# Down weights of a 4-bit gated feed-forward: scales multiplied on VectorE, four buffers for packed weights and scales

**Trace summary.** How to read it: one execution, slowest core, us unless ns; L and a number is a source line. 1 busy time by engine, 2 the same in 40 slices (tenths; PEclk the granted TensorE clock), 3 DMA queues, 4 the chain that set the end, 5 groups by cost and what they waited for, 6 DMA issues and landing times.

```text
span 2525.9 us, 48208 instructions
## 1 busy us (share of the span) xinstructions
PE 2331.9 (92%) x20416; PEld 1279.5 (51%) x20416; DVE 1345.2 (53%) x2028; ACT 855.9 (34%) x1379; POOL 719.5 (28%) x511
## 2 busy tenths in 40 slices
PE   6598969999999997897499999999999999999998
PEld 3254537777777763443144444444444543444443
DVE  5444247666777641656566666666666669200011
ACT  3211105677777672233233323333333222100000
POOL 1432231222222221334333333333333334200000
PEclk9799978999999998999699999999999999899999
DMA  4231132122112201221332332233222375613110
GB/s 167 94 104 63 50 80 85 36 53 52 44 37 52 52 21 43 84 84 59 83 79 55 84 76 76 59 84 76 71 63 72 97 201 125 231 51 123 34 34 34
DMA packets 118199, 193.59 MB, mean 77 GB/s; under 512 B 16160, under 2 KB 83488, under 8 KB 115072
## 3 DMA queue, kind: packets, MB, share of 16 engines
q1 hardware_dynamic: 117984, 190.50, 26.2%
HBM read 139.86 MB, written 50.07 MB: 75 GB/s over the span
## 4 chain that ended last, share of the span: by engine, by line
PE 45%; DVE 3%; DMA 1%; issue 1%; POOL 1%; SPq 0%; ACT 0%; DVEq 0%; POOLq 0%; ACTq 0%
PE d_ps L1213 31%; PE d_ps L1239 14%; DVE d_side L1452 1%; DVE d_side L1450 1%; DVE d_side L1462 1%; DVE region L1467 1%; DMA d_side<-in_down_sz 1%; POOL d_side L1603 0%; DMA d_side<-in_gu_sz 0%; SPq L1135 0%; POOL d_side L1598 0%; POOL d_side L1585 0%; DVE d_side L1400 0%; ACT region L1321 0%; SPq L1108 0%
## 5 line engine op out<-in xcount | busy, mean ns | idle before, releaser
L1213 PE MATMUL d_ps<-region,d_side 128*128 128x512 f16 (+1 forms) x3696 | 800.4, 380 | 30.1 <-DVE d_side L1400 30.1
L1213 PEld LDWEIGHTS d_ps<-region,d_side 128*128 128x128 f16 (+1 forms) x3696 | 370.1, 100 | 460.3 <-DVE d_side L1400 30.5
L1239 PE MATMUL d_ps<-region,d_side 128*128 128x512 f16 (+1 forms) x2112 | 467.0, 384 | 12.2 <-DVE region L1467 12.1
L754 DVE TENSOR_REDUCE b_mpart<-b_m 128x4 f32<-128x512 f32 x576 | 357.3, 685 | 176.2 <-PE b_m L644 176.1
L700 ACT ACTIVATE region<-b_st,k_score 128x512 f32<-128x512 f32 x576 | 349.1, 696 | 88.1 <-PE b_st L631 87.1
L1239 PEld LDWEIGHTS d_ps<-region,d_side 128*128 128x128 f16 (+1 forms) x2112 | 206.5, 98 | 272.5 <-DVE region L1467 21.8
L662 PE MATMUL b_av<-region,held 128*32 128x128 f32 x4608 | 233.7, 275 | 0.0
L662 PE MATMUL b_av<-region,b_ones 128*32 128x128 f32 x4608 | 231.3, 273 | 0.0
L644 PE MATMUL b_m<-b_kst,b_qst 96*128 96x128 f16 x2304 | 230.7, 226 | 0.6 <-DVE b_mpart L754 0.6
L631 PE MATMUL b_st<-b_qst,b_kst 98*128 98x512 f16 x576 | 219.3, 385 | 5.6 <-ACT region L700 5.4
L644 PEld LDWEIGHTS b_m<-b_kst,b_qst 96*128 96x128 f16 x2304 | 174.5, 100 | 85.5 <-DVE b_mpart L754 17.4
(11 more groups left out here) (142 smaller groups left out, 2118.1 us busy)
## 6 DMA issues: line engine op xcount, KB each, us to landing
d_side<-in_gu_sz SPq DMA_DIRECT2D x80, 256.0 KB, 6.7
h_rows<-d_side SPq DMA_DIRECT2D x60, 256.0 KB, 2.5
d_side<-h_rows SPq DMA_DIRECT2D x6, 2304.0 KB, 13.7
b_qst<-q_rows SPq DMA_DIRECT2D x48, 256.0 KB, 4.3
d_side<-in_down_sz SPq DMA_DIRECT2D x43, 256.0 KB, 5.5
d_side<-in_gu_q SPq DMA_DIRECT2D x20, 512.0 KB, 6.0
a_xin<-in_x SPq DMA_DIRECT2D x16, 512.0 KB, 6.4
q_rows<-a_rhl SPq DMA_DIRECT2D x64, 128.0 KB
```

Of the source, the lines that this page charges most:

```text
L754: nc.vector.tensor_reduce(mpart[:, :, l, s - base(l)], M[G % M_RING][:].rearrange("p (h c) -> p h c", h=GQ), AX.X, ALU.max).then_inc(m_red, 1)
L1213: last = nc.tensor.matmul(bank(e, j)[0:w, :], wc[c % 2][:, j, a, k, 0:w], K.X[:, 4 * b:4 * b + 4, FACTOR[j], x, k, :], start=(j in OPENS a ...
L1239: last = nc.tensor.matmul(D[i % 4][:, h * 512:(h + 1) * 512], hs[i // 4 % 2][0:w, c, a, cols], wd[0:w, c, b, h * 512:(h + 1) * 512], start ...
```

**Starting point.**

| what | value |
| --- | --- |
| time, median of 3 (lowest to highest) | 2529.44 us (2529.07 to 2529.93) |
| the profiled execution: its time, its span | 2527.69 us, 2525.9 us |
| busy: PE, DVE, ACT, POOL | 2331.9, 1345.2, 855.9, 719.5 us |
| L1603, multiply by the scales, POOL, 128x1024 f32, 22 times | 2334 / 2347 / 3318 ns (min / median / max) |
| L1450 and L1452, unpack, DVE, 11 times each | 680 / 2868 / 2871 and 682 / 2869 / 2873 ns |
| 2040 to 2060 us: PE busy, matmuls, DMA | 19.31 us, 89, share 0.86, 238 GB/s |
| 2060 to 2080 us: PE busy, matmuls, DMA | 16.62 us, 63, share 0.92, 231 GB/s |
| 2160 to 2180 us: PE busy, matmuls, DMA | 20.00 us, 91, share 0.90, 318 GB/s |
| granted clock, share of 2.4 GHz: 2060 to 2080, 2140 to 2160, most else | 0.83, 0.69, 1.00 |
| loads of h (2304 KB), median from issue to landing | 13.7 us |

**Reference program.**

```python
def dequantize(W_q, scale, zero):            # W_q: two nibbles per int32
    w = jnp.stack([W_q >> 4 & 15, W_q & 15], axis=-1).reshape(out, half * 2)
    w = w.reshape(out, -1, 64)
    return ((w - zero[:, :, None]) * scale[:, :, None]).reshape(out, half * 2)
...
g = jnp.einsum('bsh,ih->bsi', x, Wg)         # 2048 tokens, 1024 -> 2752
u = jnp.einsum('bsh,ih->bsi', x, Wu)
h = jax.nn.silu(g) * u
y = jnp.einsum('bsi,hi->bsh', h, Wd)         # 2752 -> 1024
out = x + layernorm(y)
```

**Patch.** The multiplication by the scales moves from GpSimd to VectorE, each one directly behind its subtraction or behind the unpacking near it. Packed weights and scales get four buffers in place of two. The two new ones lie in the region that the gate and up operands leave free after the last product (`mm`), and that the residual rows `x1` use later; so the loads of groups 2 and 3 wait for that product, both stand ahead of the loads of h for chunks 9 to 21, the `x1` loads move behind all loads of down weights and wait for the last multiplication.

```diff
-                w, k = width(2 * g), g % 2
-                sp.wait_ge(w_nib, 4 * CHUNKS - 4 + 4 * k)
-                wait(sp, d_nib, 2 * (g - 1))
-                sp.dma_start(dq[0:w, k, :], down_q[g * P:g * P + w, :]).then_inc(dq_in[k], 16)
-                sp.wait_ge(w_mul, 4 * CHUNKS - 4 + 4 * k)
-                wait(sp, d_mul, 2 * (g - 1))
+                w, k = width(2 * g), g % D_RING          # D_RING = 4
+                if g < 2:
+                    sp.wait_ge(w_nib, 4 * CHUNKS - 4 + 4 * k)
+                elif g < D_RING:
+                    sp.wait_ge(mm, N_PROD * N_E)
+                else:
+                    sp.wait_ge(d_nib, 2 * (g - D_RING + 1))
+                sp.dma_start(dq[k][0:w, :], down_q[g * P:g * P + w, :]).then_inc(dq_in[k], 16)
+                if g < 2:
+                    sp.wait_ge(w_mul, 4 * CHUNKS - 4 + 4 * k)
+                elif g >= D_RING:
+                    sp.wait_ge(d_mul, 2 * (g - D_RING + 1))
...
             load_down(2)
+            load_down(3)
             store(2 * CHUNKS - 1)
...
             load_h(0, *FIRST[3], h_in[3])
-            load_down(3)
+            for g in range(4, GROUPS + 1):
+                load_down(g)
+            sp.wait_ge(d_mul, CHUNKS)
             load_x1(0)
             load_x1(1)
-            for g in range(4, GROUPS + 1):
-                load_down(g)
...
+            def down_scaled(c):
+                n = width(c)
+                dve.wait_ge(d_sub, c + 1)
+                nc.vector.tensor_tensor(dwf[0:n, c % 2, :], dwf[0:n, c % 2, :], dsz[c // 2 % D_RING][0:n, 0, :], ALU.mult)\
+                    .then_inc(d_mul, 1)
...
             for c in range(3, CHUNKS):
                 if c + 1 < CHUNKS:
                     down_shifted(c + 1)
+                    down_scaled(c + 1)
                 if c + 2 < CHUNKS:
                     down_unpack(c + 2)
                 down_low(c)
...
-            for c in range(4, CHUNKS):
-                down_scaled(c)
```

More of the change, by code:

```diff
@@ L1035 @@
 N_E = 2 * CHUNKS
+D_RING = 4
 def phase_ffn(nc, K, gu_q, gu_sz, down_q, down_sz, x1_dram, h_dram, out):
@@ L1058, in phase_ffn @@
         hs = [f16(44 * i, 44 * i + 44).rearrange("p (c x n) -> p c x n", c=CHUNKS, x=2) for i in range(2)]
-        dq = f16(44, 52).bitcast(I32).rearrange("p (r n) -> p r n", r=2)
-        dsz = f32(52, 68).rearrange("p (r x n) -> p r x n", r=2, x=2)
         dnib = f16(68, 72).bitcast(I32)
@@ L1063, in phase_ffn @@
         wd = K.region[:, 0:CHUNKS * 2 * E].rearrange("p (c x n) -> p c x n", c=CHUNKS, x=2)
-        rest = K.region[:, CHUNKS * 2 * E:CHUNKS * 2 * E + 8 * E].bitcast(F32).rearrange("p (r n) -> p r n", r=4)
-        x1, z = rest[:, 0:2, :], rest[:, 2:4, :]
+        rest = K.region[:, CHUNKS * 2 * E:CHUNKS * 2 * E + 12 * E]
+        x1, z = (rest[:, i * 4 * E:(i + 1) * 4 * E].bitcast(F32).rearrange("p (r n) -> p r n", r=2) for i in range(2))
+        dq = [ap.bitcast(I32) for ap in (f16(44, 48), f16(48, 52), rest[:, 0:2 * E], rest[:, 2 * E:4 * E])]
+        dsz = [ap.bitcast(F32).rearrange("p (x n) -> p x n", x=2)
+               for ap in (f16(52, 60), f16(60, 68), rest[:, 4 * E:8 * E], rest[:, 8 * E:12 * E])]
         st6 = sb("st6", [P, 2, 2, 6], F32)
@@ L1080, in phase_ffn @@
         h_out = [sem(f"h_out{i}") for i in range(2)]
-        dq_in, dz_in = [sem(f"dq_in{i}") for i in range(2)], [sem(f"dz_in{i}") for i in range(2)]
+        dq_in, dz_in = [sem(f"dq_in{i}") for i in range(D_RING)], [sem(f"dz_in{i}") for i in range(D_RING)]
         d_nib, d_sub, d_mul, d_hi, d_lo = (sem(n) for n in ("d_nib", "d_sub", "d_mul", "d_hi", "d_lo"))
@@ L1110, in load_down @@
             def load_down(g):
-                w, k = width(2 * g), g % 2
-                sp.wait_ge(w_nib, 4 * CHUNKS - 4 + 4 * k)
-                wait(sp, d_nib, 2 * (g - 1))
-                sp.dma_start(dq[0:w, k, :], down_q[g * P:g * P + w, :]).then_inc(dq_in[k], 16)
-                sp.wait_ge(w_mul, 4 * CHUNKS - 4 + 4 * k)
-                wait(sp, d_mul, 2 * (g - 1))
+                w, k = width(2 * g), g % D_RING
[10 more added lines that the diff above has]
+                    sp.wait_ge(d_mul, 2 * (g - D_RING + 1))
                 for q in range(w // 32):
                     src = down_sz[g * 4 + q:g * 4 + q + 1].rearrange("a x n -> (a x) n")
-                    sp.dma_start(dsz[q * 32:(q + 1) * 32, k, :, :], src.partition_broadcast(32)).then_inc(dz_in[k], 16)
+                    sp.dma_start(dsz[k][q * 32:(q + 1) * 32, :, :], src.partition_broadcast(32)).then_inc(dz_in[k], 16)
             def store(e):
@@ L1444, in down_unpack @@
                 g, n = c // 2, width(c)
-                dve.wait_ge(dq_in[g % 2], (g // 2 + 1) * 16)
+                dve.wait_ge(dq_in[g % D_RING], (g // D_RING + 1) * 16)
                 wait(dve, d_sub, c)
@@ L1449, in down_unpack @@
                 if c % 2 == 0:
-                    ins = nc.vector.tensor_scalar(dnib[0:n, :], dq[0:n, g % 2, :], 4, 15, ALU.logical_shift_right, ALU.bitwise_and)
+                    ins = nc.vector.tensor_scalar(dnib[0:n, :], dq[g % D_RING][0:n, :], 4, 15, ALU.logical_shift_right, ALU.bitwise_and)
                 else:
-                    ins = nc.vector.tensor_scalar(dnib[0:n, :], dq[0:n, g % 2, :], 15, None, ALU.bitwise_and)
+                    ins = nc.vector.tensor_scalar(dnib[0:n, :], dq[g % D_RING][0:n, :], 15, None, ALU.bitwise_and)
                 ins.then_inc(d_nib, 1)
@@ L1457, in down_shifted @@
                 dve.wait_ge(d_nib, c + 1)
-                dve.wait_ge(dz_in[g % 2], (g // 2 + 1) * 64 if g < GROUPS else g // 2 * 64 + LASTW // 32 * 16)
+                dve.wait_ge(dz_in[g % D_RING], (g // D_RING + 1) * 64 if g < GROUPS else g // D_RING * 64 + LASTW // 32 * 16)
                 wait(dve, d_lo, c - 1)
@@ L1461, in down_shifted @@
                     dve.wait_ge(w_lo, N_PROD * CHUNKS)
-                nc.vector.tensor_tensor(dwf[0:n, c % 2, :], dnib[0:n, :], dsz[0:n, g % 2, 1, :], ALU.subtract).then_inc(d_sub, 1)
+                nc.vector.tensor_tensor(dwf[0:n, c % 2, :], dnib[0:n, :], dsz[g % D_RING][0:n, 1, :], ALU.subtract).then_inc(d_sub, 1)
+            def down_scaled(c):
[3 more added lines that the diff above has]
+                    .then_inc(d_mul, 1)
             def down_low(c):
@@ L1532, in _ @@
                     down_unpack(1)
+                    down_scaled(0)
                 else:
                     down_shifted(2)
+                    down_scaled(2)
                 part_w(e, 0)
@@ L1542, in _ @@
                     down_shifted(1)
+                    down_scaled(1)
                 else:
@@ L1545, in _ @@
                     down_shifted(3)
+                    down_scaled(3)
                 part_w(e, 1)
@@ L1598, in gated2 @@
                 nc.gpsimd.tensor_tensor(t[0:n, :], t[0:n, :], g2[0:n, :], ALU.mult).then_inc(h2_ok, 1)
[L1600 to L1604, removed]
             for q in range(5):
@@ L1613, in _ @@
                     combine(c + 1, 1)
-                if e >= N_E - 2:
-                    down_scaled(2 * (e - N_E + 2))
                 part_v(e)
@@ L1619, in _ @@
                         combine(c + 1, q)
-                if e >= N_E - 2:
-                    down_scaled(2 * (e - N_E + 2) + 1)
                 gated2(e)
-            for c in range(4, CHUNKS):
-                down_scaled(c)
             for i in range(NT - 1):
```

**Outcome.** Faster: a run takes 0.65% less time than it did.

The kernel after takes 2512.04 us (median of four, 2511.78 to 2514.0), the kernel before, run beside it, 2529.26 us: a ratio of 0.9935, 95% interval 0.9917 to 0.9952; the medians differ by 17 us. The profiled execution took 2512.18 us, its span is 2510.4 us.

The account below looks back on a forecast made before the run. TensorE waits for down weights, paced by VectorE and by loads queued behind h. Low parts at 4.7 us a chunk end at 2142, tile 4 starts near 2161 in place of 2175, a 14 us gain: 2515.5 us, from 2508 to 2522.

Parts of the forecast that it names:

- TensorE loses 21.3 us to waits for weights and some 3 us to a lower clock behind them: First four token tiles of the down product: 96.3 us of work in 117.6 us, the most that can be won.
- The pace of VectorE is the main loss: Down-weight chunks: VectorE's 5.53 us a chunk falls to 4.7 with the multiplication, below TensorE's 5.13.
- The waits of 10.43 and 2.58 us for group 3 are the second loss: VectorE's unpacking and subtraction of chunk 6 wait for loads queued behind h; group 3 now comes ahead of them.
- The last low part at 2142 us: VectorE's last chunk: group 4's first low part at about 2076, fourteen more at 4.7 us, ending at 2142, not 2156.
- The load of h holds token tile 4: Behind the last low part: h takes 18 to 20 us against 16.7 of matmuls; tile 4 starts near 2161, not 2175.
- On the other side: Multiplications in steps 42 and 43 hold up gating, TensorE starts late, loads still starve VectorE: about 2536 us; slower 0.03.

**Why the prediction was right.**

The forecast was 2515.5 us with a range of 2508 to 2522; the time is 2512.04 us. The down weights are made in chunks of 128 inner rows, two of which (a group) share their loads; VectorE has to finish a chunk with its low part (the low float16 half of each weight) before TensorE can use it, and TensorE works through the first four token tiles chunk by chunk meanwhile. The main cause of the gain is that GpSimd no longer works beside VectorE. VectorE's unpacking of a chunk, a step that has nothing to do with the multiplication's data, took 2.87 us while GpSimd multiplied and takes 0.69 us alone. So VectorE got through a chunk in 4.42 us in place of 5.53 although it took over a step of 1.23 us, and TensorE, which needs 5.13 us a chunk, waits for weights only once more, behind a load. With the multiplication moved alone, and two buffers as before, the kernel took 2509.24 us against 2527.92; with GpSimd given useless work beside VectorE again, the gain was gone (2531.5 us); with the four buffers and the new order of loads alone there was none (2529.29 us).

Point by point:

- *TensorE loses 21.3 us to waits for weights and some 3 us to a lower clock behind them.* Right as the upper bound: the down product became 15.9 us shorter (479.2 to 463.4 us), and what is left of the loss is one stop of 3.33 us, nearly 3 us lost to the half clock behind it (384 matmuls took 85.81 us; at the 0.216 us each of the last 1584 they would take 82.9), and 0.85 us for h.
- *The pace of VectorE is the main loss, and the multiplication costs there what the subtraction does.* Right: 1.22 to 1.23 us each. The chunk came out at 4.42 us, not 4.7, since the steps follow each other with next to no gap (the gaps were put at 0.3 us a chunk too much).
- *The waits of 10.43 and 2.58 us for group 3 are the second loss, and the new order ends them.* Half right. They ended for group 3, and 7.29 and 3.09 us appeared for group 4, as the sum had it (which put the landing of group 4 near 2073 us; its zeros came at 2076). What the prediction did not see is a wait of 4.00 us for the zeros of group 2: VectorE waited 14.4 us for loads in all, where it had waited 13.0. So the second loss was moved, not won back, and the four buffers and the new order alone, with 9.9 us of such waits left, took 2529.29 us, the same as before. What stopped it from costing TensorE as much as before is the pace: with the multiplication moved alone, 10.65 us of waits for group 3 cost TensorE 3.16 us. What ending the waits would be worth at 5.53 us a chunk, no run shows.
- *The last low part at 2142 us.* It came at 2138.7, from misses that partly cancel. The low part with fourteen more behind it ended at 2080.6 us, not near 2076, for group 4 landed later. The fourteen behind it took 58.1 us in place of 65.8: 4 us less by the pace, and 3.8 us less because the last two have nothing left to unpack or, at the end, to subtract.
- *The load of h holds token tile 4, the first behind the four worked side by side, for 2 or 3 us, and it starts near 2161.* The load held it for 0.85 us, and tile 4 started at 2159.93. The 18 to 20 us put down for the load were 20.18. But TensorE had more left to do behind the last low part than the 78 matmuls (16.7 us) of the sum: it worked to 2159.08, 20.4 us, since VectorE at 4.42 us a chunk runs ahead of it. From its one stop on, TensorE's own work paced this stretch, and even an h that was there at once would have let tile 4 start only 0.85 us earlier.
- *On the other side, the multiplications in the last two gating steps could delay TensorE.* They did not: the down product began at 2038.70 us in place of 2038.32, and VectorE's unpacking in those steps became shorter, 0.68 us where it had been up to 2.47. (One of the four multiplications there, beside GpSimd's gating work, took 2.30 us.)

So the mechanism was right, and that tile 4 came within about 1 us of its forecast start is in part luck: the later landing (4.6 us) was made up for by a faster chunk and by shorter last chunks. In the traces the gain is 15.5 us of span, where 14 were forecast; the medians of the times differ by 17.2 us, or by 15.9 against the 2527.92 us of the kernel before in its nineteen later runs, which spread over 6.2 us. The rest of the 3.5 us by which the time lies below the forecast is within that spread.

The buffers and the new order may even cost a little. In the traces the down product takes 463.4 us with them and 459.6 us without, both with the multiplication on VectorE. The loads of groups 2 and 3 then wait for the last gate and up product, since their new buffers lie in its operands' memory. So in the 20 us ahead of it the DMA engines carry 79 GB/s in place of 136, and behind it their busy share is 1.04 in place of 0.93. TensorE's stop was 3.33 us with the lower clock behind it, against two of 1.51 and 1.65 us at the full clock. The loads of the residual rows, too, now stand right ahead of the load of h that starts tile 4. The measured times of the two kernels (ratios 0.9935 and 0.9929 to before, each uncertain by 0.0015 or more) don't tell them apart, the trace without them is of the fastest of four executions, and no run isolates this cost, so it is argued from the traces, not shown.

**What to carry to other kernels.**

Work moved from VectorE to GpSimd is not free for VectorE when they run at once. Look at the durations of VectorE's own steps, their minimum beside their median: a step that takes 0.68 us in one place and 2.87 in another may be waiting inside its "busy" time, and no list of waits shows it; look at what runs beside it. Moving the other engine's work back can then make the busier engine faster.

A wait for a load while the DMA engines are busy all the time is worth only what the consumer cannot catch up later (here 10.65 us of waits cost TensorE 3.16 us once VectorE was the faster), and putting one load ahead of the others moved the wait to the next. Ask for the pace first, and for the buffers after it; and add up all waits for loads before and after, for they can move to another group.

**What the runs showed of the hardware.**

- While a 128x1024 float32 `tensor_tensor` of GpSimd (2.3 us) ran, VectorE's `tensor_scalar` on int32 took 2.87 us in place of 0.69, and its `scalar_tensor_tensor` with two operands in SBUF 2.91 us in place of 1.28; the VectorE step that started 0.16 us ahead of GpSimd's was not slowed, nor was ScalarE's (1.15 us).
- It goes the other way too: GpSimd's last multiplication, started 0.16 us behind a low part of VectorE, took 3.32 us in place of 2.34, and the spare GpSimd subtraction took 2.27 us behind an unpacking under way, 1.89 us where VectorE was idle when it started.
- The two engines' steps, one behind the other on VectorE (1.22 + 0.69 us), are shorter than both "in parallel" (2.87 us).
- After a stop of 3.33 us TensorE was granted 0.50 of its clock, the 1.2 GHz level, for about 5 us, and did 10 matmuls of 512 columns in the first 4.03 of them, in place of 19. After stops of 1.51 and 1.65 us, with 5.35 us of matmuls between them, the granted clock stayed at 1.00.
